# The second expert mixture of an eight-part network: tokens regrouped by chosen expert into 23 blocks of 128 rows

**Profile.** One profiled execution on the slowest core, in us unless ns is written; L12 is line 12 of the kernel. 1 busy time (PEld: TensorE's weight loads), 2 busy tenths in 40 slices (PEclk: granted clock), 3 DMA queues, 4 the chain that ended last, 5 costly groups with the idle time before them and its releaser, 6 DMA issues. The chain is left out here.

```text
span 1817.4 us, 27427 instructions
## 1 busy us (share of the span) xinstructions
PE 1530.0 (84%) x9332; PEld 1198.5 (66%) x9332; DVE 1030.9 (57%) x2283; ACT 770.6 (42%) x1782; POOL 182.1 (10%) x566
## 2 busy tenths in 40 slices
PE   5577779989876857767799999999969999999967
PEld 3454457763545724445578888888857888878756
DVE  5678655557575658898456666666653333323334
ACT  3677533325313336676244333433334333333323
POOL 0000000000253000000000000000003333333110
PEclk9899889979796876797699999999988999999998
DMA  7211021100000012110221111111020000000000
GB/s 237 83 56 51 20 84 48 59 1 1 1 1 1 0 49 80 46 46 35 87 73 63 56 56 55 55 55 55 1 116 1 1 1 1 0 0 1 1 1 24
DMA packets 32453, 72.61 MB, mean 40 GB/s; under 512 B 3555, under 2 KB 14179, under 8 KB 30581
## 3 DMA queue, kind: packets, MB, share of 16 engines
q1 hardware_dynamic: 32372, 71.57, 11.2%
HBM read 64.15 MB, written 7.41 MB: 39 GB/s over the span
## 5 line engine op out<-in xcount | busy, mean ns | idle before, releaser
L723 PE MATMUL bank<-layer_experts_x_parts,yer_experts_weight_parts 128*128 128x512 f32 (+1 forms) x1584 | 388.7, 395 | 2.4 <-ACT layer_experts_work L774 2.4
L723 PEld LDWEIGHTS bank<-layer_experts_x_parts,yer_experts_weight_parts 128*128 128x128 f32 (+1 forms) x1584 | 278.9, 182 | 72.2 <-ACT layer_experts_work L774 3.0
L736 PEld LDWEIGHTS bank<-yer_experts_weight_parts,yer_experts_hidden_parts 128*128 128x128 f32 (+1 forms) x1584 | 205.7, 190 | 21.8 <-DVE yer_experts_hidden_parts L850 6.9
L736 PE MATMUL bank<-yer_experts_weight_parts,yer_experts_hidden_parts 128*128 128x256 f32 (+1 forms) x1584 | 212.3, 283 | 5.6 <-DVE yer_experts_hidden_parts L850 5.6
L357 PE MATMUL bank<-ident,layer_attention_work 128*128 128x128 f32 x640 | 147.0, 336 | 82.4 <-DVE layer_attention_work L476 52.9
L838 DVE TENSOR_TENSOR layer_experts_work<-bank,layer_experts_work 128x512 f32<-128x512 f32 (+1 forms) x132 | 91.1, 690 | 184.2 <-ACT layer_experts_work L782 184.2
L357 PEld LDWEIGHTS bank<-ident,layer_attention_work 128*128 128x128 f32 x640 | 81.5, 162 | 147.6 <-ACT layer_attention_work L420 71.6
L782 ACT ACTIVATE layer_experts_work<-bank 128x512 f32<-128x512 f32 (+1 forms) x132 | 78.7, 596 | 185.5 <-PE bank L723 185.5
L430 ACT ACTIVATE layer_attention_work<-bank 128x128 f16<-128x128 f32 (+3 forms) x256 | 112.0, 437 | 94.4 <-PE bank L367 93.5
L790 ACT ACTIVATE yer_experts_hidden_parts<-layer_experts_work 128x512 fp32r<-128x512 f32 (+1 forms) x132 | 83.5, 633 | 155.1 <-DVE layer_experts_work L843 155.1
L470 DVE TENSOR_REDUCE layer_attention_work<-bank 128x1 f32<-128x128 f32 (+3 forms) x256 | 125.0, 488 | 41.4 <-PE bank L350 36.2
(11 more groups left out here) (289 smaller groups left out, 2246.1 us busy)
## 6 DMA issues: line engine op xcount, KB each, us to landing
layer_experts_ring<-in_l_gu SPq DMA_DIRECT2D x10, 1280.0 KB, 5.8
layer_attention_big<-qk_parts SPq DMA_DIRECT2D x128, 96.0 KB
layer_experts_combine_b<-combine_weights SPq DMA_DIRECT2D x18, 512.0 KB, 3.8
layer_experts_ring<-in_l_down SPq DMA_DIRECT2D x10, 640.0 KB, 7.1
qk_parts<-layer_attention_big SPq DMA_DIRECT2D x8, 768.0 KB, 6.3
layer_attention_big<-qk_parts SPq DMA_DIRECT2D x64, 64.0 KB
layer_experts_ring<-in_l_gu SPq DMA_DIRECT2D x8, 352.0 KB, 4.2
layer_attention_wq<-in_l_wq SPq DMA_DIRECT2D x1, 2048.0 KB, 9.8
```

Source lines behind the costliest of these rows:

```text
L723: last = pe.matmul(c.bank[2 * (k % 2) + m][0:rows, :], split_weights(ch, 0, a)[:, kk, m, :], x_parts[:, b, kk, half * 512:(half + 1) * 512 ...
L736: last = pe.matmul(Y[t // 2][:, (t % 2) * D:(t % 2 + 1) * D], hidden_parts[0:rows, a, k % 2, q * P:(q + 1) * P], split_weights(k // 2, 1, ...
```

**Starting point.**

| | before |
|---|---|
| median of 3 runs | 1813.63 us (1812.68 to 1819.66) |
| span of the profiled execution (its own time is not listed apart) | 1817.4 us |
| mean granted TensorE clock | 0.912 |
| TensorE busy | 1530.0 us, 84% |
| VectorE busy | 1030.9 us, 57% |
| ScalarE busy | 770.6 us, 42% |
| GpSimd busy | 182.1 us, 10% |
| DMA | 72.61 MB, 40 GB/s over the span |

**Task.**

```python
E, TOPK, H, I, NSH = (8, 2, 256, 640, 2)
scores = jax.nn.sigmoid(jnp.einsum('th,eh->te', xt, w_router))
topk_w, topk_i = jax.lax.top_k(scores, TOPK)
topk_w = topk_w / jnp.sum(topk_w, axis=-1, keepdims=True)
comb = jnp.zeros((T, E)).at[jnp.arange(T)[:, None], topk_i].add(topk_w)
gate = jax.nn.silu(jnp.einsum('th,eih->tei', xt, wg))
up = jnp.einsum('th,eih->tei', xt, wu)
expert_out = jnp.einsum('tei,ehi->teh', gate * up, wd)
out = jnp.einsum('te,teh->th', comb, expert_out)
sgate = jax.nn.silu(jnp.einsum('th,jih->tji', xt, sg))
sup = jnp.einsum('th,jih->tji', xt, su)
out = out + jnp.einsum('tji,jhi->th', sgate * sup, sd)
```

**Change tried.** The second mixture gets a new `mixture`; the first keeps the old one, renamed `dense_mixture`. The two shared experts are still computed over all tokens, in 20 units. The router counts the tokens of each expert and gives each token two places in a list in which every expert's tokens begin at a multiple of 128, 23 blocks at most. Sixteen indirect transfers of GpSimd write the normalised rows, with weights and token numbers, to these places in DRAM. For each block, SyncE reads the expert's number, loads that expert's gate, up and down weights (1,280 KB and 640 KB) and the block's 128 rows; the rows are turned and split, multiplied with gate and up (18 matmuls, 7,680 columns), the hidden layer is turned and split, and 15 down matmuls (3,840 columns) follow. All weights are split anew for each block. The block's result is scaled and written back by an indirect transfer to two lists in token order, which are read and added to `x` at the end. Empty places hold zeros, written in the first attention by two transfers of 3.1 MB. Weights that were tiles of their own now lie in an arena whose space the later parts use again. The diff, cut to its core:

```diff
+def layer0_loads(sp, c):
+    early_loads(sp, c)
+    sp.wait_ge(c.blank_ready, 1)
+    for xg in c.xg_dram:
+        sp.dma_start(xg.rearrange("(b p) n -> p b n", p=P), c.blank).then_inc(c.prefilled, 16)
...
-              c.l0_wo, 1.0 / HD ** 0.5, Before(), c.l0_bo, False, lambda sp: early_loads(sp, c))
+              c.l0_wo, 1.0 / HD ** 0.5, Before(), c.l0_bo, False, lambda sp: layer0_loads(sp, c), routing_constants)
...
+CHOICES = 2
+BLOCKS = (CHOICES * TOK + 8 * (P - 1)) // P
...
+RING = 3
...
+    pool.memset(c.blank, 0.0).then_inc(made, 1)
...
+    pool.iota(c.blank[:, :, ROW - 1], [[P, BLOCKS]], base=SPARE, channel_multiplier=1,
...
+    def high_gu(act, i, kk):
+        if kk == 0:
+            act.wait_ge(gu_loaded[i % RING], 16 * (i // RING + 1))
+            gu_free(act, i)
+        act.activation(gu_part(i, 0, kk), raw_gu_piece(i, kk), ACT.Copy).then_inc(gu_high, 1)
+    def low_gu(dve, i, kk):
+        dve.wait_ge(gu_high, GU_PIECES * i + kk + 1)
+        dve.tensor_tensor(gu_part(i, 1, kk), raw_gu_piece(i, kk), as_f32(gu_part(i, 0, kk)),
+                          ALU.subtract).then_inc(gu_split, 1)
+    def high_down(act, i):
+        act.wait_ge(down_loaded[i % RING], 16 * DOWN_DMAS * (i // RING + 1))
+        down_free(act, i)
+        for piece in range(DOWN_PIECES):
+            act.activation(down_piece(i, 0, piece), raw_down_piece(i, piece), ACT.Copy)\
+                .then_inc(down_high, 1)
+    def low_down(pool, i):
+        for piece in range(DOWN_PIECES):
+            pool.wait_ge(down_high, DOWN_PIECES * i + piece + 1)
+            pool.tensor_tensor(down_piece(i, 1, piece), raw_down_piece(i, piece),
+                               as_f32(down_piece(i, 0, piece)), ALU.subtract).then_inc(down_split, 1)
...
+            def load_weights(i, e):
+                if i >= RING:
+                    sp.wait_ge(gu_split, GU_PIECES * (i - RING + 1))
+                sp.dma_start(raw_gu[:, i % RING, :], gu_dram[e]).then_inc(gu_loaded[i % RING], 16)
+                if i >= RING:
+                    sp.wait_ge(down_split, DOWN_PIECES * (i - RING + 1))
...
+                sp.dma_start(into[:, 0:FULL, :], rows_of[0:FULL * P, :]
...
+            def load_block_weights(b):
+                e = sp.value_load(block_expert[0:1, b:b + 1], min_val=0, max_val=E - 1)
+                load_weights(SH + b, e)
+            def load_rows(b):
+                if b >= RING:
+                    sp.wait_ge(rows_turned, b - RING + 1)
+                sp.dma_start(gathered[:, b % RING, :], xg_dram[b * P:(b + 1) * P, 0:D])\
+                    .then_inc(rows_loaded[b % RING], 16)
+            for s in range(SH):
+                load_weights(s, E + s)
+            sp.wait_ge(blocks_ready, 1)
+            for b in range(RING):
+                load_block_weights(b)
+            sp.wait_ge(scattered, 16 * CHOICES * NT)
+            for b in range(RING):
+                load_rows(b)
+            sp.dma_start(meta, xg_dram[:, D:ROW].rearrange("(b p) n -> p b n", p=P))\
+                .then_inc(meta_loaded, 16)
+            for b in range(RING, BLOCKS):
+                load_block_weights(b)
+                load_rows(b)
+            for r in range(Y_RING):
+                sp.wait_ge(y_stored[r], 16 * len(range(r, BLOCKS, Y_RING)))
+            for h in range(2):
...
+                for choice in range(CHOICES):
+                    at = choice * TOK + h * SEQ
+                    sp.dma_start(y_back[choice][:, part, :], y_dram[at:at + SEQ, :]
+                                 .rearrange("(t p) n -> p t n", p=P)).then_inc(y_loaded[h], 16)
+        @block.gpsimd
+        def _(pool):
...
+            for i in range(min(SH, 1)):
+                low_down(pool, i)
+            pool.wait_ge(c.prefilled, 32)
...
+            pool.wait_ge(slots_ready, 1)
+            for t in range(NT):
+                for choice in range(CHOICES):
+                    pool.indirect_dma_start(
+                        out=xg_dram, out_offset=bass.IndirectOffsetOnAxis(place[:, choice, t:t + 1], 0),
+                        in_=rows[:, t, :], in_offset=None, bounds_check=SLOTS - 1)\
+                        .then_inc(scattered, 16)
+            for i in range(1, SH):
+                low_down(pool, i)
+            def store_y(b):
+                pool.wait_ge(y_copied, b + 1)
+                pool.indirect_dma_start(
+                    out=y_dram, out_offset=bass.IndirectOffsetOnAxis(target[:, b:b + 1], 0),
+                    in_=y_out[:, b % Y_RING, :], in_offset=None, bounds_check=Y_ROWS - 1)\
+                    .then_inc(y_stored[b % Y_RING], 16)
+            pool.wait_ge(meta_ready, 1)
+            for b in range(BLOCKS + 2):
+                if b < BLOCKS:
+                    low_down(pool, SH + b)
+                if b >= 2:
+                    store_y(b - 2)
...
+            if SH:
+                pe.wait_ge(xs_split, NT // 2)
+                for k in range(NU):
+                    unit_gate_up(k)
+                    if k == 1:
+                        count()
+                        pe.wait_ge(counts_read, 1)
+                    if k >= 2:
+                        unit_down_of(k - 2)
...
+            def turn_rows(b):
+                pe.wait_ge(rows_loaded[b % RING], 16 * (b // RING + 1))
+                if b >= 1:
+                    pe.wait_ge(rows_split, b)
...
+                    pe.wait_ge(shared_added, 2)
...
+                last.then_inc(rows_turned, 1)
+            def gate_up(b, j):
+                lo, hi = PIECES[j]
+                if j == 0:
+                    pe.wait_ge(gu_split, GU_PIECES * (SH + b + 1))
+                    pe.wait_ge(rows_split, b + 1)
...
+                if b >= SETS:
+                    if hi <= INTER:
+                        pe.wait_ge(silu_done, b - SETS + 1)
+                    else:
+                        pe.wait_ge(product_done, b - SETS + 1)
...
+                if j == len(PIECES) - 1:
+                    last.then_inc(gu_done, 1)
+            def turn_hidden(b):
+                pe.wait_ge(product_done, b + 1)
+                if b >= 1:
+                    pe.wait_ge(hidden_split, b)
...
+                last.then_inc(hidden_turned, 1)
+            def down(b):
+                pe.wait_ge(hidden_split, b + 1)
+                pe.wait_ge(down_split, DOWN_PIECES * (SH + b + 1))
+                if b >= 1:
+                    pe.wait_ge(y_copied, b)
...
+                last.then_inc(down_done, 1)
+            turn_rows(0)
+            turn_rows(1)
+            for b in range(BLOCKS):
+                gate_up(b, 0)
+                if b >= 1:
+                    turn_hidden(b - 1)
+                for j in range(1, len(PIECES)):
+                    gate_up(b, j)
+                if b >= 1:
+                    down(b - 1)
+                if b + 2 < BLOCKS:
+                    turn_rows(b + 2)
+            turn_hidden(BLOCKS - 1)
+            down(BLOCKS - 1)
...
+            def copy_y(b):
+                if b == 0:
+                    act.wait_ge(meta_ready, 1)
+                act.wait_ge(down_done, b + 1)
+                if b >= Y_RING:
+                    act.wait_ge(y_stored[b % Y_RING], 16 * (b // Y_RING))
+                act.activation(y_out[:, b % Y_RING, :], Y_BANK[:, 0:D], ACT.Copy,
+                               scale=share[:, b:b + 1]).then_inc(y_copied, 1)
+            high_rows(0)
+            for b in range(BLOCKS + 2):
+                if 1 <= b <= BLOCKS:
+                    silu_of(b - 1)
+                if b >= 2:
+                    copy_y(b - 2)
+                if b + 1 < BLOCKS:
+                    high_rows(b + 1)
+                    for kk in range(GU_PIECES):
+                        high_gu(act, SH + b + 1, kk)
+                if 1 <= b <= BLOCKS:
+                    high_hidden(b - 1)
+                if b < BLOCKS:
+                    high_down(act, SH + b)
...
+            if SH:
+                for q in range(2):
+                    dve.wait_ge(unit_down, NU - 1)
+                    dve.tensor_tensor(c.x[:, 2 * q:2 * q + 2, :], c.x[:, 2 * q:2 * q + 2, :],
+                                      Y[q][:, :].rearrange("p (t d) -> p t d", t=2), ALU.add)\
...
+            low_rows(0)
+            for b in range(BLOCKS + 1):
+                if b >= 1:
+                    product_of(b - 1)
+                if b + 1 < BLOCKS:
+                    low_rows(b + 1)
+                    for kk in range(GU_PIECES):
+                        low_gu(dve, SH + b + 1, kk)
+                if b >= 1:
+                    low_hidden(b - 1)
+                if b == 0:
+                    meta_of()
+            for h in range(2):
...
+                dve.wait_ge(y_loaded[h], 16 * CHOICES)
+                for q in (2 * h, 2 * h + 1):
...
+                    dve.tensor_tensor(y_back[0][:, pair, :], y_back[0][:, pair, :], y_back[1][:, pair, :],
+                                      ALU.add).then_inc(y_added, 1)
```

(126 more changed lines are left out.)

400 lines of the change are left out of this document (added).

**Effect.** New time over old: 0.942, so faster.

The changed kernel takes 1710.43 us (1707.01 to 1714.53, 4 runs) against 1813.51 us before: a ratio of 0.942, 95% interval 0.939 to 0.946, so 103 us less. The profiled execution took 1712.97 us, its span is 1711.3 us at a mean clock of 0.901.

What follows compares the result with a forecast made beforehand. TensorE was taken to bound the second mixture: 80 units removed (-331 us), blocks +207, routing and filling +10, end +15, start +10, sum -89 us, so 1725 us, range 1670 to 1785.

Steps and rivals of the forecast that it cites:

- the blocks: Second mixture: the 23 added blocks, at 9.0 us each, cost 207 us.
- the start: First attention: 6.3 MB of zeros, 17 us at 378 GB/s, go ahead of its stores in the queue and add 10 us.
- The ring: Block loop: splitting every block's weights anew makes the chain through ScalarE, VectorE and TensorE set the pace.
- hand-overs and clock: Block loop: hand-overs raise 7.6 us a block to 8.5, and some loss of clock raises it to 9.0.
- the bare chain: Between successive blocks' down matmuls: copies, two subtractions, hidden rest and down matmuls take 7.6 us before hand-overs.
- The slow clock as the way to the other side: Idle gaps in the blocks halve the clock: 13.4 us a block, 308 us, time 1826 us; chance of slower 0.05.
- Routing and filling, 10 us: Second mixture, after the shared units: routing and filling the pipeline add 10 us.
- The end, 15 us: Second mixture's end: the last block, its store, the reading back and the sums add 15 us.

**Why the prediction was right, and where its terms were off.**

The kernel got faster because TensorE, which was full in the second mixture at clock 1.00, lost 80 of its 100 units of 4.18 us (334 us) and got 23 blocks instead that took 183 us from the first gate and up matmuls to the last down matmuls. That is the main cause: the part shrank from 445.9 to 315.6 us. The forecast of 1725 us was 15 us above the measured 1710, by errors that went both ways: the blocks were priced 24 us too high and the start 11 us too low. That they partly cancelled is luck.

- *The blocks.* I said that splitting the weights anew for each block would make a ring through ScalarE, VectorE and TensorE the pace, with 7.6 us of bare work, 8.5 us with hand-overs, and took 9.0 us for some loss of clock. The ring was right: its two weight subtractions stand in front of the hidden layer's rest, for which TensorE waited 1.4 us in nearly every block. With only the hidden layer's work moved between the weight halves this wait fell from 23.9 to 0.2 us in a stretch of 130 us, and with only a quarter of the gate and up weights loaded a block kept its 7.72 us. The term that was mis-sized is what I put on top of the bare ring, 1.4 us a block for hand-overs and clock: a block took 7.72 us, 0.1 above the bare chain. That the bare chain came so close is partly luck. Measured from start to start in one block, its links are 0.63 us for the output and row copies (I had 0.8), 1.31 for the first weight copy (1.27), 2.81 for the two subtractions (2.97), 0.87 for the hidden rest (0.82) and 2.09 for the down matmuls (1.7); hand-overs are inside these numbers. 23 blocks took 183 instead of 207 us; the first and the last of them took about 6 us more than this pace.
- *The slow clock as the way to the other side.* It did not come about in the steady blocks: the windows from 1050 to 1200 us all show 1.00, with TensorE busy 20 to 21 of 25 us. Only the first blocks (1025 to 1050 us), where TensorE once waited 5.6 us in one piece, ran at 0.93.
- *The start.* I put the 6.3 MB of zeros in the queue ahead of the first attention's stores at 10 us. They cost 18 to 20 us: the first scores started at 66.81 instead of 47.84 us, and with the zeros issued behind the attention's loads they started at 48.36 us and the kernel took 1690.5 us. I had let half of the transfer time hide behind the wait that was there before; but the attention's stores come after the zeros, and the head loads wait for the stores, so nearly all of it (17 us at the 378 GB/s of the busiest window before, 19 by the trace) was added to that wait.
- *Routing and filling, 10 us.* The shared units and the step to the blocks took 98.3 us, 14.7 us more than 20 units of 4.18 us. But the dense part before had lost 7.2 us itself (425.2 us for its 100 units instead of 418), so the net cost is 7.5 us.
- *The end, 15 us.* From the last down matmuls to the next part's first load 18.7 us pass, against 4.2 us before: 14.5 us, as forecast.

The terms add up: -334.4 + 183.4 + 7.5 + 14.5 and 1.4 us less ahead of the first unit give the part's 130 us; with 20.7 us in front of it and 3.5 us behind it, the spans' 106 us. I have no cause for the 3.5 us, nor for the 1.7 us by which the part's start moved more than the start of the first scores (20.7 against 19.0); executions of one kernel differ by 7 us (1812.68 to 1819.66 before), so they may mean nothing.

Where the rest of the possible gain went: at 5.2 us of matmul columns a block the 23 blocks would have taken 120 us. Of the 63 us above that, about half was order. With the hidden layer between the weight halves, and a block's rows asked for ahead of its weights, a block took 6.43 us, the 23 blocks 152 us, and the kernel 1678.4 us. The first of the two changes alone gave only 12 us (1698.5 us), since the rows, asked for behind a transfer that waited for GpSimd to free a buffer, then became the wait; with a quarter of the gate and up weights on top of it the kernel took as long (1699.8 us), and the wait for rows only fell from 14.1 to 10.7 us. With both changes of order, and all the bytes, TensorE was busy 24.7 of 25 us, no engine waited for a transfer, and the DMA engines were busy 0.98 of the time. So a next step would have to cut TensorE's work first, and the bytes with it; that is argued and was not run. Nor was the better order run together with the later zeros. Whether it would pay to split each expert's weights once, and not once a block, was not tried.

**What to carry to other kernels.**

Regrouping trades matmul columns for work that is done once a block; count that work on every engine, follow one block round the ring, and take the bare chain as the pace before adding margins to it (here 7.6 us forecast, 7.72 measured). When the order of one ring is mended, look for the transfer that is issued behind somebody else's wait: an engine that issues its transfers in program order makes a small load as late as the release ahead of it (here 128 rows, about 1 us a block). And a transfer that nobody needs for a long time can cost its full length if the next store on the path stands behind it in the queue (here 6.3 MB of zeros, 18 to 20 us).

**What the runs showed that I had not expected.**

VectorE and GpSimd held each other up when both worked in SBUF. In the router's steps of the changed kernel (timeline, same columns):

```profile
927.73 2.94 POOL L761 TENSOR_TENSOR layer_experts_down_parts<-arena,layer_experts_down_parts 128x1280 fp32r<-128x1280 f32 x1 [17.03 <-ACT layer_experts_down_parts L755]
928.02 2.68 DVE L1101 TENSOR_TENSOR layer_experts_work<-layer_experts_work 128x8 f32<-128x8 f32 x1
```

An addition of 128x8 elements, 0.17 us in the kernel before, took 2.68 us and ended at 930.70 us, just as GpSimd's subtraction ended at 930.67. In the first blocks the two ran beside each other for longer:

```profile
1030.09 2.94 POOL L761 TENSOR_TENSOR layer_experts_down_parts<-arena,layer_experts_down_parts 128x1280 fp32r<-128x1280 f32 x1 [66.00 <-DVE layer_experts_work L1226]
...
1030.99 7.48 DVE L748 TENSOR_TENSOR layer_experts_gu_parts<-arena,layer_experts_gu_parts 128x1280 fp32r<-128x1280 f32 x2
...
1033.55 3.58 POOL L761 TENSOR_TENSOR layer_experts_down_parts<-arena,layer_experts_down_parts 128x1280 fp32r<-128x1280 f32 x1 [0.52 <-ACT layer_experts_down_parts L755]
```

Two subtractions of VectorE, 2.89 us elsewhere, took 7.48 us beside two of GpSimd, one of which was stretched from 2.94 to 3.58 us. The line's summary (duration in ns, shortest, median, longest) shows the longer of the two:

```profile
L748 DVE TENSOR_TENSOR layer_experts_gu_parts<-arena,layer_experts_gu_parts x50: 1484/1488/4159, 921.9 to 1192.8; 128x1280 fp32r<-128x1280 f32 x50
```

So the first took about 7.48 - 4.16 = 3.32 us and ended near 1034.31 us, 1.28 us after GpSimd's first one had ended (1033.03); GpSimd's second one lasted 0.64 us longer than the first, as if it had begun near 1034.19; and VectorE's second one ended at 1038.47, 1.34 us after GpSimd's second (1037.13). They went in turns, and TensorE waited 5.58 us for the hidden layer's rest behind them (its down matmuls started at 1039.26 us). The Trainium skill says in "Trainium Architecture — The Big Picture", section "What this means for kernel authors", that VectorE and GpSimd share a pair of ports to SBUF and that it is held as an exclusive lock, not shared by bandwidth. The trace agrees in both cases: the engines ran one after the other, not both at half speed. No run took one of the two away, so this rests on the times alone. With the hidden layer moved between the weight halves, where GpSimd's subtraction begins about 0.3 us before VectorE's second one ends, GpSimd's took 3.08 us in the median instead of 2.94, which points the same way. In the steady blocks of the changed kernel the two mostly missed each other: beside GpSimd's subtraction (1194.39 to 1197.33 us) VectorE ran two operations with an operand in PSUM, 0.82 us each, no longer than their mean, and then stood idle.
